# Layer norms by Newton columns and log(1+x) by a series inside a recurrence, its output tail reordered, side work packed anew

## The chip, the cores and the metric

The kernel runs on the 8 cores of one Trainium2 chip. Each core takes 4 of the 32 sequences of a batch (64 tokens each, 128 features) and shares nothing with the others. The time is that of the slowest core, in microseconds (us), and a figure for a kernel is the median of its runs. Engines: TensorE (PE, with its weight loads PEld), VectorE (DVE), ScalarE (ACT), GpSimd (POOL) and SyncE (SP), which issues the DMAs.

## The reference

Eight residual blocks in a row, each fed with a layer norm of x:

```
x = x + attention(ln(x), context)            # 16 heads
x = x + low_rank_ffn(ln(x))                  # gelu
x = x + recurrence(ln(x), context)           # 64 steps, one after another
x = x + experts_top1(ln(x))                  # 8 experts + 1 shared
x = x + mlstm(ln(x), context)                # log_sigmoid of a forget gate; layer norm by heads
x = x + quantised_conv_ffn(ln(x))
x = x + sampled_attention(ln(x), context)
x = x + experts_top2(ln(x))
ln(x) = (x - mean) / sqrt(var + 1e-5)        # over the 128 features
```

The recurrence, per step, with c and h the cell and hidden state:

```
gates = [x_t, attn] @ W_ih.T + b_ih + h @ W_hh.T + b_hh
c = sigmoid(f)*c + sigmoid(i)*tanh(g);  h = sigmoid(o)*tanh(c)
alpha = softmax((h @ Wq.T) . context)
attn = tanh([alpha @ context, h] @ Wout.T + b_out)     # also this step's output
```

## The kernel before

Features lie on the partitions, so a layer norm is a matmul with a centring matrix, a Square on ACT, a matmul with a matrix of 1/128 (which gives the variance of each token on all 128 partitions), a Sqrt on ACT, a RECIPROCAL on DVE over the whole tile and a product: `ln_tensor`, `ln_scalar`, `ln_vector` (L150 to L173).

The program has three parts. In the **head** (to 47.8 us) the packs of weights land and the first quarter of the tokens goes through attention and ffn. Then the **recurrence** runs 64 steps (`l_step_tensor`, `l_step_vector`, `l_step_scalar`). Its steps are a chain over three engines: gates (PE, L631, which needs the last step's `l_attn`), tanh (ACT, L693), cell (DVE, L674 to L676), tanh (ACT, L695), h (DVE, L679), scores (PE, L643), their maximum (DVE, L680), Exp (ACT, L697), transpose (DVE, L683), context (PE, L663, against `l_cw`, the context already projected by half of Wout), the sum with `l_hp` (h's own projection plus b_out, L648 and L681) on DVE (L688), a transpose (DVE, L689) and the last Tanh (ACT, L699). While it waits PE issues matmuls on zeros (`l_fill`, L625), 4 before the scores and 5 after the context. In the **tail** (from 415.4 us) the remaining blocks run for the second half of the tokens.

The other work of the first half of the tokens is laid **beside the recurrence**: each step has three places ("thirds") where an engine calls `meanwhile(3t)`, `meanwhile(3t+1)`, `meanwhile(3t+2)` and issues the side units that are due there. Third 0 stands, on DVE, behind L680 and L681; on ACT between the second tanh (L695) and Exp (L697); on PE ahead of the scores. Third 1 stands ahead of the context, third 2 at the step's end: on DVE behind L689, on ACT behind L699, on PE behind L663, where side work takes the place of the five fills. Which unit goes where is a table (`SLOTS`, `AT`, `early_slot`, `later_slot`): a norm takes 2 units, the experts 12 units in third 2 alone, the mLSTM 8 units in third 2 alone, the quantised ffn 9 units in thirds 0 and 2. The side work in the recurrence holds seven norms: two of part 1 of the early blocks (steps 9 and 12) and norm4, norm5, heads5, norm6, norm7 (steps 33, 46, 54, 55, 60), and one logarithm: `l5_scalar` takes Abs, Exp(-|f|), Ln(1+...) on ACT (L1084 to L1086, step 47).

ACT's functions lie in tables. Sqrt, Ln and Gelu are each not in the one that Exp and Tanh share, so the compiler puts an ACT_TABLE_LOAD ahead of each and another ahead of the next Exp or Tanh.

Of the kernel before, what the change touches and what calls it, by code (L numbers as in the profile page):

```python
# [76 lines left out]
def build(nc, w, mask, out):  # L77
    ctx = ExitStack()
    with ctx:
# [339 lines left out]
        def early_tensor(pe, part):  # L419
# [31 lines left out]
            for which in (1, 2):  # L451
                yield at + 1
                pe.wait_ge(x_done, done(part, which))
                yield from ln_tensor(pe, at + 1, 2 * part + which, x_bt[:, :, t0:t1], B * (t1 - t0))
                if part == 0:
                    a1_project_rest(pe, 3 + 2 * which)
                if which == 1:
                    yield from f2_tensor(pe, at + 3, part)
# [1368 lines left out]
```

## Time and profile before

| | us |
|---|---|
| median of 3 runs | 586.66 (585.77 to 587.26) |
| the profiled execution, its own time | 586.85 |
| its span on the slowest core (core 3) | 585.3 |
| spans of the 8 cores | 575.0 to 585.3 |
| recurrence (47.8 to 415.4 us of the span) | 367.6 |
| tail | 169.9 |

Busy shares of the span: PE 72%, DVE 49%, ACT 31%, POOL 6%. No engine is busy all the time; what sets the end is the chain that runs over the engines. The views used are the table of stretches (busy time and granted clock of TensorE by stretch), the timeline of single steps and the groups of instructions by line.

### The profile page before, as it was taken

To read this page: it belongs to the slowest core of one execution; us is meant where nothing else is said; L and a number is where in the kernel's file an instruction comes from. 1 tells how busy PE (TensorE), PEld (TensorE's weight loads), DVE (VectorE), ACT (ScalarE), POOL (GpSimd) and SP (SyncE) were. 2 spreads that over 40 slices of the span, in tenths; PEclk is the share of its full clock that TensorE was granted. 3 is DMA by queue.
4 is the path that set the end of the run, shared out by engine and by line. 5 is a ranking of instruction groups with operands and counts; after the bars stand their busy time and mean duration, and the time that the engine had idled before them with its cause. 6 is when DMAs were issued, how large, how long until landed. Compare 5 with 4: busy or idle time off the path is not lost.

```text
span 585.3 us, 17355 instructions; the slowest of 8 cores (575.0 to 585.3 us)
## 1 busy us (share of the span) xinstructions
PE 420.3 (72%) x7402; PEld 265.9 (45%) x7402; DVE 284.7 (49%) x1112; ACT 182.7 (31%) x596; POOL 35.5 (6%) x61
## 2 busy tenths in 40 slices
PE   3667876687768887678877984777698843464597
PEld 2555443353434443345543542443477722352366
DVE  1325546434455444565553545564545455334644
ACT  2044343443212222422234125323324333143011
POOL 1710006300020000000000000000000000000000
PEclk9977676667968999798995656677769555556889
DMA  8001322223320000000000000000000000000000
GB/s 239 12 2 38 79 88 62 62 63 77 108 64 2 3 2 3 3 2 3 2 2 2 1 3 2 2 1 3 1 0 3 1 1 0 1 2 1 1 1 9
DMA packets 3820, 13.92 MB, mean 24 GB/s; under 512 B 544, under 2 KB 672, under 8 KB 3488
## 3 DMA queue, kind: packets, MB, share of 16 engines
q1 hardware_dynamic: 3744, 12.82, 7.8%
q8 instruction: 59, 0.97, 0.7%
q14 instruction: 17, 0.14, 0.1%
HBM read 12.68 MB, written 0.13 MB: 22 GB/s over the span
## 4 chain that ended last, share of the span: by engine, by line
PE 50%; DVE 26%; ACT 16%; issue 6%; DMA 1%; DVEq 0%; SPq 0%; ACTq 0%
PE ps L625 9%; PE ps L631 4%; ACT l_p L697 4%; PE ps L643 4%; PE ps L804 4%; PE ps L663 3%; PE ps L813 3%; PE ps L791 3%; DVE l_pt L683 3%; ACT L165 3%; DVE l_nmax L680 2%; DVE ln_r L168 2%; PE ps L224 2%; DVE l_uv L674 2%; PE ps L617 2%
## 5 line engine op out<-in xcount | busy, mean ns | idle before, releaser
L625 PE MATMUL ps<-l_fill 128*128 128x384 bf16 x330 | 84.7, 394 | 1.6 <-DVE m_l L927 1.3
L625 PEld LDWEIGHTS ps<-l_fill 128*128 128x128 bf16 x330 | 30.6, 110 | 34.7 <-issue 23.9
L674 DVE SCALAR_TENSOR_TENSOR l_uv<-l_tt 128x64 f32<-128x64 f32 x64 | 16.0, 250 | 56.2 <-ACT l_tt L693 55.8
L699 ACT ACTIVATE l_attn<-l_yt 128x4 f32<-128x4 f32 x64 | 13.2, 205 | 86.2 <-DVE l_yt L689 86.2
L697 ACT ACTIVATE l_p<-ps,l_nmax 128x65 f32<-128x65 f32 x64 | 20.3, 317 | 56.9 <-DVE l_nmax L680 56.8
L643 PE MATMUL ps<-l_cq,l_hm 128*4 128x64 f32 x512 | 21.0, 239 | 23.4 <-DVE l_hm L679 23.2
L656 PE MATMUL ps<-l_sum,pack_lstm 128*4 128x1 f32 x512 | 13.7, 166 | 31.5 <-ACT l_p L697 31.3
L631 PE MATMUL ps<-pack_lstm,l_attn 128*4 128x128 f32 x504 | 31.1, 328 | 6.8 <-ACT l_attn L699 6.5
L617 PE MATMUL ps<-pack_lstm,xn 128*4 128x128 f32 x512 | 33.1, 342 | 0.0
L680 DVE TENSOR_REDUCE l_nmax<-ps 128x1 f32<-128x65 f32 x64 | 14.4, 225 | 36.5 <-PE ps L643 36.5
L168 DVE RECIPROCAL ln_r<-ln_r 128x132 f32<-128x132 f32 (+5 forms) x16 | 16.8, 1052 | 31.1 <-ACT ln_r L165 31.1
L693 ACT ACTIVATE l_tt<-ps 128x96 f32<-128x96 f32 x64 | 16.1, 251 | 49.3 <-PE ps L631 48.4
L656 PEld LDWEIGHTS ps<-l_sum,pack_lstm 128*4 128x4 f32 x512 | 7.2, 85 | 52.7 <-ACT l_p L697 52.6
L663 PE MATMUL ps<-l_cw,l_pt 128*4 128x32 f32 x1024 | 21.1, 206 | 11.3 <-DVE l_pt L683 7.5
L653 PE MATMUL ps<-pack_lstm,l_hm 128*4 128x128 f32 x504 | 28.9, 306 | 0.0
L695 ACT ACTIVATE l_tc<-l_ct 128x4 f32<-128x4 f32 x64 | 13.1, 205 | 50.3 <-DVE l_ct L676 50.3
L791 PE MATMUL ps<-mx_hid,pack_moe 128*128 128x132 f32 (+2 forms) x108 | 23.2, 343 | 4.5 <-DVE mx_hid L855 4.5
L804 PE MATMUL ps<-mx_xn,pack_moe 128*128 128x132 f32 (+2 forms) x108 | 26.1, 373 | 0.0
L683 DVE STREAM_TRANSPOSE l_pt<-l_p 128x64 f32<-128x64 f32 x64 | 15.6, 244 | 21.1 <-ACT l_p L697 20.6
L813 PE MATMUL ps<-mx_xw,pack_moe 128*128 128x132 f32 (+2 forms) x108 | 25.6, 367 | 0.0
L892 ACT ACTIVATE mx_th<-ps 128x264 f32<-128x264 f32 (+2 forms) x27 | 12.1, 450 | 39.8 <-PE ps L804 39.8
L688 DVE SCALAR_TENSOR_TENSOR l_y<-ps,l_rcp,l_hp 128x32 f32<-128x32 f32 x64 | 16.0, 250 | 15.6 <-PE ps L663 15.3
(311 smaller groups left out, 826.7 us busy)
## 6 DMA issues: line engine op xcount, KB each, us to landing
pack_moe<-in_moe SPq DMA_DIRECT2D x16, 433.0 KB, 3.5
pack_lstm<-in_lstm SPq DMA_DIRECT2D x1, 1586.5 KB, 13.7
pack_attn<-in_attn SPq DMA_DIRECT2D x1, 1048.5 KB, 8.6
pack_mid<-in_mid SPq DMA_DIRECT2D x2, 485.5 KB, 3.5
pack_mid<-in_mid SPq DMA_DIRECT2D x2, 485.0 KB, 3.6
pack_first<-in_first SPq DMA_DIRECT2D x1, 448.0 KB, 3.4
pack_ffn<-in_ffn SPq DMA_DIRECT2D x1, 402.5 KB, 9.7
out_x<-pack_first SPq DMA_DIRECT2D x1, 128.0 KB, 1.7
```

The lines of the kernel that those rows point to most:

```text
L168: begin(nc.vector.reciprocal(ln_r[:, 0:cols], ln_r[:, 0:cols]).wait_op(ln_std, n + 1, GE))
L617: nc.tensor.matmul(g[32 * j:32 * j + B], xn[:, t:TOK:T], w_x[:, j, :], start=True, stop=False)
L625: nc.tensor.matmul(ps[:, SC, 128:128 + FILL], l_fill16[:, 0:128], l_fill16[:, 0:FILL], start=True, stop=True)
L631: mm = nc.tensor.matmul(g[32 * j:32 * j + B], l_attn[:, t - 1, :], w_a[:, j, :], start=False, stop=True)
L643: mm = nc.tensor.matmul(score[32 * j:32 * j + B, 0:T], l_hm[:, cut(j, B)], l_cq[:, cut(j, T)], start=False, stop=True)
L653: nc.tensor.matmul(g[32 * j:32 * j + B], l_h, w_h[:, j, :], start=False, stop=False)
L663: mm = nc.tensor.matmul(ctxt[t % 2][32 * j:32 * j + B], l_pt[:, 32 * k:32 * k + B], l_cw[:, k, cut(j, 32)], start=k == 0, stop=k == 1)
L683: nc.vector.transpose(l_pt[:, :], l_p[:, 0:T]).wait_op(l_exp_ready, t + 1, GE).then_inc(l_pt_ready, 1)
L697: nc.scalar.activation(l_p[:, :], score, ACT.Exp, bias=l_nmax[:, :], accum_out=l_sum[:, :]).wait_op(l_max_ready, t + 1, GE).then_inc(l_exp ...
L791: mm = nc.tensor.matmul(ps[:, MIX_OUT, 0:cols], weight("down", e, k), mx_hid[i % 2][:, cut(k, cols)], start=i == 0 and k == 0, stop=i == l ...
L804: mm = nc.tensor.matmul(ps[:, GATE_BANK[i % 2], cut(k, cols)], weight("gate", e, k), mx_xn[:, 0:cols], start=True, stop=True)
L813: mm = nc.tensor.matmul(ps[:, up_bank[i % ahead], cut(k, cols)], weight("up", e, k), mx_xw[i % 2][:, 0:cols], start=True, stop=True)
```

## The change

**Norms.** The seven norms inside the recurrence get a new form (`lnc_tensor`, `lnc_scalar`, `lnc_vector`), in 5 units. The variance matmul is turned round, so that a token's variance stands once, as a column over 66 (or 64, 96) partitions by 2 (8 for the heads). DVE makes 1/sqrt of it by a guess from the bit pattern and two Newton steps, eight instructions; PE spreads the columns back over the partitions, ACT copies the result, DVE multiplies. The norms of the head and of the tail keep the old form.

**Logarithm.** For the first half DVE computes log(1+x) as a series in z = x/(2+x): 13 instructions in two units, in place of Ln.

**The step.** h is projected into 128 columns spread over 32 rows per sequence (`hpart`), DVE adds that to `l_cw` (which now holds b_out) into `l_ch`, and the context matmul runs on `l_ch`. Since the weights of the softmax sum to 1 after scaling, ctxt times 1/sum is the whole argument of the last Tanh, which ACT takes from PSUM with the scale `l_rcp`; one DVE transpose then gives `l_attn`. DVE's third 0 moves to a place ahead of the maximum. `FILL_AFTER` goes from 5 to 3.

**Packing.** Experts: 4 units in thirds 0 and 2, then 8 in third 2. mLSTM: 10 units in thirds 0 and 2. Early units from 18 on take every third. Separate tables serve the tail, with the old sizes. Some tiles of the sampled attention move into the shared buffer.

```diff
+        def lnc_tensor(pe, h, n, src, cols, centre="centre", mean="mean", groups=1):
+            size = cols // 2
+            nc.tensor.matmul(ps[:, LNB, 0:cols], v[centre], src, start=True, stop=True).then_inc(ln_centred, 1)
+            yield h + 1
+            pe.wait_ge(ln_squared, n + 1)
+            for i in range(2):
+                mm = nc.tensor.matmul(ps[0:size, LNB, 256 + groups * i:256 + groups * i + groups], ln_q[:, cut(i, size)], v[mean][:, 0:128:128 // groups],
+                                      start=True, stop=True)
+            mm.then_inc(ln_var, 1)
+            yield h + 3
+            pe.wait_ge(ln_std, n + 1)
+            for i in range(2):
+                for g in range(groups):
+                    y = lnc_y[0:size, groups * i + g:groups * i + g + 1].broadcast_to([size, 128 // groups])
+                    mm = nc.tensor.matmul(ps[cut(g, 128 // groups), LNB, 256 + size * i:256 + size * i + size], y, ident[0:size, 0:size], start=True, stop=True)
+            mm.then_inc(lnc_spread, 1)
+        def lnc_scalar(act, h, n, cols):
+            yield h
...
+            yield h + 3
+            nc.scalar.copy(ln_r[:, 0:cols], ps[:, LNB, 256:256 + cols]).wait_op(lnc_spread, lnc_index(n) + 1, GE).then_inc(lnc_copied, 1)
+        def lnc_vector(dve, h, n, cols, dst, eps, groups=1):
...
+            yield h + 2
+            begin(nc.vector.tensor_scalar(var, ps[0:size, LNB, 256:256 + 2 * groups], eps, None, ALU.add).wait_op(ln_var, n + 1, GE))
+            step(nc.vector.tensor_scalar(y.bitcast(I32), var.bitcast(I32), -0.5, GUESS, ALU.mult, ALU.add))
+            for k, (inner, outer) in enumerate(NEWTON):
+                step(nc.vector.tensor_tensor(t, y, var, ALU.mult))
+                step(nc.vector.scalar_tensor_tensor(t, t, inner, y, ALU.mult, ALU.mult))
+                ins = nc.vector.scalar_tensor_tensor(y, t, outer, y, ALU.add, ALU.mult)
...
+            yield h + 4
...
+            nc.vector.tensor_tensor(dst, c, r, ALU.mult).wait_op(lnc_copied, lnc_index(n) + 1, GE).then_inc(ln_done, 1)
...
-        L_TOTAL, FILL, FILL_BEFORE, FILL_AFTER = 72, 384, 4, 5
+        L_TOTAL, FILL, FILL_BEFORE, FILL_AFTER = 72, 384, 4, 3
...
-            for j in range(4):
-                mm = nc.tensor.matmul(hpart[t % 2][32 * j:32 * j + B], l_h, v["wout_h"][:, cut(j, 32)], start=True, stop=True)
+            for b in range(B):
+                mm = nc.tensor.matmul(hpart[t % 2][32 * b:32 * b + 32], l_h[:, b:b + 1].broadcast_to([128, 32]), v["wout_h"], start=True, stop=True)
...
+            meanwhile(3 * t)
             nc.vector.tensor_reduce(l_nmax[:, :], score, AX.X, ALU.max, negate=True).wait_op(l_scored, t + 1, GE).then_inc(l_max_ready, 1)
-            nc.vector.tensor_tensor(l_hp[:, :], hpart[t % 2], v["b_out"], ALU.add).wait_op(l_hp_ready, t + 1, GE).then_inc(l_hp_copied, 1)
-            meanwhile(3 * t)
+            nc.vector.tensor_tensor(l_ch[:, :, :], l_cw[:, :, :], spread(hpart[t % 2], 1, 2), ALU.add).wait_op(l_hp_ready, t + 1, GE).then_inc(l_ch_ready, 1)
...
-            nc.vector.scalar_tensor_tensor(l_y[:, :], ctxt[t % 2], l_rcp[:, :], l_hp[:, :], ALU.mult, ALU.add).wait_op(l_ctx_ready, t + 1, GE).then_inc(l_y_ready, 1)
-            nc.vector.transpose(l_yt[:, :], l_y[:, :]).wait_op(l_y_ready, t + 1, GE).then_inc(l_yt_ready, 1)
+            nc.vector.transpose(l_attn[:, t, :], l_y[:, :]).wait_op(l_y_ready, t + 1, GE).then_inc(l_attn_ready, 1)
...
-            nc.scalar.activation(l_attn[:, t, :], l_yt[:, 0:B], ACT.Tanh).wait_op(l_yt_ready, t + 1, GE).then_inc(l_attn_ready, 1)
+            act.wait_ge(l_rcp_ready, t + 1)
+            nc.scalar.activation(l_y[:, :], ctxt[t % 2], ACT.Tanh, scale=l_rcp[:, :]).wait_op(l_ctx_ready, t + 1, GE).then_inc(l_y_ready, 1)
...
+                step(nc.vector.tensor_tensor(fa, fa, z2, ALU.mult))
+                for k in range(5, 0, -1):
+                    step(nc.vector.scalar_tensor_tensor(fa, fa, SERIES[k], z2, ALU.add, ALU.mult))
```

Where the new norm stands: VectorE (DVE) at steps 45 and 46, norm5 of the side work. `l_pt` to `l_yt` and `l_uv` to `l_ct` are the recurrence's own. Before, ahead of the last sum of step 46:

```order
L683 STREAM_TRANSPOSE l_pt<-l_p 128x64
L684 RECIPROCAL l_rcp<-ps 128x1
L168 RECIPROCAL ln_r<-ln_r 128x132
L173 TENSOR_TENSOR l_xn<-ps,ln_r 128x4x33
L688 SCALAR_TENSOR_TENSOR l_y<-ps,l_rcp,l_hp 128x32
L689 STREAM_TRANSPOSE l_yt<-l_y 128x32
```

Now, from the end of step 45 to the cell of step 46:

```order
L747 STREAM_TRANSPOSE l_attn<-l_y 128x32
L210 TENSOR_SCALAR lnc_v<-ps 66x2
L211 TENSOR_SCALAR lnc_y<-lnc_v 66x2
L213 TENSOR_TENSOR lnc_t<-lnc_y,lnc_v 66x2
L214 SCALAR_TENSOR_TENSOR lnc_t<-lnc_t,lnc_y 66x2
L215 SCALAR_TENSOR_TENSOR lnc_y<-lnc_t,lnc_y 66x2
L213 TENSOR_TENSOR lnc_t<-lnc_y,lnc_v 66x2
L214 SCALAR_TENSOR_TENSOR lnc_t<-lnc_t,lnc_y 66x2
L215 SCALAR_TENSOR_TENSOR lnc_y<-lnc_t,lnc_y 66x2
L735 SCALAR_TENSOR_TENSOR l_uv<-l_tt 128x64
```

One wide RECIPROCAL in third 1 has become eight narrow instructions in third 2 of the step before; the product (L224) follows in third 1 of step 46.

TensorE (PE) over one step that carries no side work, from the context of the step before to the projection of h. Before:

```order
L663 MATMUL ps<-l_cw,l_pt 4x32 x8
L625 MATMUL ps<-l_fill 128x384 x5
L631 MATMUL ps<-pack_lstm,l_attn 4x128 x4
L617 MATMUL ps<-pack_lstm,xn 4x128 x4
L619 MATMUL ps<-l_bias,l_ones 4x128 x4
L625 MATMUL ps<-l_fill 128x384 x4
L640 MATMUL ps<-l_colmask,l_rowmask 32x65 x4
L643 MATMUL ps<-l_cq,l_hm 4x64 x4
L648 MATMUL ps<-pack_lstm,l_hm 4x32 x4
```

Now:

```order
L724 MATMUL ps<-l_ch,l_pt 4x32 x8
L686 MATMUL ps<-l_fill 128x384 x3
L692 MATMUL ps<-pack_lstm,l_attn 4x128 x4
L678 MATMUL ps<-pack_lstm,xn 4x128 x4
L680 MATMUL ps<-l_bias,l_ones 4x128 x4
L686 MATMUL ps<-l_fill 128x384 x4
L701 MATMUL ps<-l_colmask,l_rowmask 32x65 x4
L704 MATMUL ps<-l_cq,l_hm 4x64 x4
L709 MATMUL ps<-pack_lstm,l_hm 32x128 x4
```

Two fills are gone between the context and the next gates, and h's projection writes 32 rows by 128 columns where it wrote 4 by 32. Behind the last step of the recurrence the three compute engines have the same instructions in the same order as before.

## Rows read from the trace of the kernel before

**Rows 1.** Stretches: length, busy us (x instructions) by engine, PE clock, DMA, GB/s.

```profile
47.80:139.80 92.00, 68.92 (x1346) 39.02 (x1342) 46.03 (x186) 35.90 (x129) 17.19 (x24) 0.69 0.25 68
139.80:232.20 92.40, 71.80 (x1566) 36.74 (x1558) 45.68 (x229) 21.94 (x114) 3.38 (x4) 0.92 0.12 35
232.20:298.40 66.20, 52.79 (x1046) 33.42 (x1034) 37.67 (x169) 19.74 (x86) 0.00 (x0) 0.92 0.01 2
298.40:406.80 108.40, 80.21 (x1413) 45.28 (x1407) 54.34 (x238) 39.74 (x138) 0.00 (x0) 0.67 0.01 2
```

**Rows 2.** Timeline, undisturbed step 28: start us, us, instruction, idle time before, releaser.

```profile
209.15 0.40 PE L631 MATMUL ps<-pack_lstm,l_attn 128*4 128x128 f32 x8
...
209.62 0.25 ACT L693 ACTIVATE l_tt<-ps 128x96 f32<-128x96 f32 x1 [0.57 <-PE ps L631]
...
210.87 0.17 DVE L679 SCALAR_TENSOR_TENSOR l_hm<-l_ot,l_tc 128x4 f32<-128x4 f32 x1 [0.18 <-ACT l_tc L695]
...
211.45 0.23 DVE L680 TENSOR_REDUCE l_nmax<-ps 128x1 f32<-128x65 f32 x1 [0.42 <-PE ps L643]
...
212.15 0.24 DVE L683 STREAM_TRANSPOSE l_pt<-l_p 128x64 f32<-128x64 f32 x1 [0.37 <-ACT l_p L697]
...
212.45 0.30 PE L663 MATMUL ps<-l_cw,l_pt 128*4 128x32 f32 x16
...
212.76 0.97 PE L625 MATMUL ps<-l_fill 128*128 128x384 bf16 x5
212.82 0.25 DVE L688 SCALAR_TENSOR_TENSOR l_y<-ps,l_rcp,l_hp 128x32 f32<-128x32 f32 x1 [0.21 <-PE ps L663]
213.11 0.21 DVE L689 STREAM_TRANSPOSE l_yt<-l_y 128x32 f32<-128x32 f32 x1
...
213.66 0.40 PE L631 MATMUL ps<-pack_lstm,l_attn 128*4 128x128 f32 x8
```

**Rows 3.** Timeline of the norm at step 33, end of the step.

```profile
236.51 1.28 ACT L165 ACT_TABLE_LOAD   x1
...
237.81 0.37 ACT L165 ACTIVATE ln_r<-ps,eps_ln 128x132 f32<-128x132 f32 x1
...
238.20 1.28 ACT L693 ACT_TABLE_LOAD   x1
238.21 0.98 DVE L168 RECIPROCAL ln_r<-ln_r 128x132 f32<-128x132 f32 x1 [1.96 <-ACT ln_r L165]
```

**Rows 4.** Groups by line, 47.8 to 415.4 us: busy us, mean ns, idle before.

```profile
L697 ACT ACTIVATE l_p<-ps,l_nmax 128x65 f32<-128x65 f32 x64 | 20.3, 317 | 56.9 <-DVE l_nmax L680 56.8
...
L694 ACT ACTIVATE l_tt<-ps 128x32 f32<-128x32 f32 x64 | 12.3, 193 | 0.0
...
L165 ACT ACT_TABLE_LOAD x7 | 9.0, 1283 | 0.1
...
L855 DVE TENSOR_TENSOR mx_hid<-mx_th,ps 128x264 f32<-128x264 f32 x9 | 3.9, 429 | 1.1 <-PE ps L813 0.3
...
L1086 ACT ACT_TABLE_LOAD x1 | 1.3, 1283 | 0.0
```

**Rows 5.** Timeline of DVE, the expert choice at step 34: a chain of narrow instructions.

```profile
243.78 0.17 DVE L900 TENSOR_REDUCE m_best<-m_logits 66x2 f32<-66x16 f32 x1
243.98 0.17 DVE L901 TENSOR_TENSOR m_cand<-m_logits,m_best 66x16 f32<-66x16 f32 x1
```

**Rows 6.** Timeline of step 20, at the lower clock, no side work on PE.

```profile
170.89 0.61 PE L631 MATMUL ps<-pack_lstm,l_attn 128*4 128x128 f32 x8 [0.34 <-ACT l_attn L699]
...
175.31 1.78 PE L625 MATMUL ps<-l_fill 128*128 128x384 bf16 x5
...
177.02 0.61 PE L631 MATMUL ps<-pack_lstm,l_attn 128*4 128x128 f32 x8
```

**Rows 7.** Timeline of PE at step 38, one expert in third 2.

```profile
262.37 0.30 PE L663 MATMUL ps<-l_cw,l_pt 128*4 128x32 f32 x16
...
264.51 0.40 PE L631 MATMUL ps<-pack_lstm,l_attn 128*4 128x128 f32 x8
```

More of the change, by code:

```diff
@@ L630, in l_step_tensor @@
                 for j in range(4):
-                    mm = nc.tensor.matmul(g[32 * j:32 * j + B], l_attn[:, t - 1, :], w_a[:, j, :], start=False, stop=True)
+                    mm = nc.tensor.matmul(g[32 * j:32 * j + B], l_attn[:, t - 1, 0:B], w_a[:, j, :], start=False, stop=True)
                     if j == 0:
@@ L1084, in l5_scalar @@
             nc.scalar.activation(fa, f, ACT.Abs).wait_op(l5_gcopied, c + 1, GE).then_inc(l5_abs, 1)
-            nc.scalar.activation(fa, fa, ACT.Exp, scale=-1.0).wait_op(l5_abs, 3 * c + 1, GE).then_inc(l5_abs, 1)
-            nc.scalar.activation(fa, fa, ACT.Ln, bias=1.0).wait_op(l5_abs, 3 * c + 2, GE).then_inc(l5_abs, 1)
+            nc.scalar.activation(fa, fa, ACT.Exp, scale=-1.0).wait_op(l5_abs, 2 * c + 1, GE).then_inc(l5_abs, 1)
+            if c == 1:
+                nc.scalar.activation(fa, fa, ACT.Ln, bias=1.0).wait_op(l5_abs, 2 + 2, GE).then_inc(l5_abs, 1)
+            h0 += l5_late(c)
             for i in range(PAIRS):
@@ L1468, in build @@
         ALL, WIDE, LAST = (0, 1, 2), (0, 2), (2,)
-        NORM, AT = 2, {}
-        SLOTS = [0]
-        for stage, units, thirds in (("norm4", NORM, ALL), ("mix4", len(ITEMS) + 3, LAST), ("norm5", NORM, ALL), ("lstm5", 8, LAST), ("heads5", NORM, ALL),
-                                     ("norm6", NORM, ALL), ("ffn6", 9, WIDE), ("norm7", NORM, ALL), ("attn7", 20, ALL), ("norm8", NORM, ALL),
-                                     ("route8", ROUTE, ALL), ("mix8", len(ITEMS) + 2, WIDE)):
-            AT[stage] = len(SLOTS)
+        AT, SLOTS = [{}, {}], [0]
+        for stage, units, thirds, alone in (("norm4", 5, ALL, 2), ("mix4", 4, WIDE, 4), ("mix4 rest", len(ITEMS) - 1, LAST, len(ITEMS) - 1), ("norm5", 5, ALL, 2),
+                                            ("lstm5", 10, WIDE, 8), ("heads5", 5, ALL, 2), ("norm6", 5, ALL, 2), ("ffn6", 9, WIDE, 9), ("norm7", 5, ALL, 2)):
+            AT[0][stage] = len(SLOTS)
+            AT[1][stage] = sum(n for _, n in AT[1].values()) + 1, alone
             for _ in range(units):
                 SLOTS.append(next(s for s in range(SLOTS[-1] + 1, SLOTS[-1] + 4) if s % 3 in thirds))
+        AT[1] = {stage: first for stage, (first, _) in AT[1].items()}
+        SAMPLED, NORM8, ROUTE8 = 0, 0, 2
         def later_tensor(pe, c):
@@ L1532, in later_scalar, with norm @@
-            yield from ln_scalar(act, AT["norm7"], ln_index(c, 4), NB, eps_ln)
+            def norm(stage, which, cols, eps):
+                if c == 0:
+                    return lnc_scalar(act, AT[c][stage], ln_index(c, which), cols)
+                return ln_scalar(act, AT[c][stage], ln_index(c, which), cols, eps)
+            yield from norm("norm4", 0, na, eps_ln)
+            yield from mx_scalar(act, AT[c]["mix4"], c, False)
+            yield from norm("norm5", 1, na, eps_ln)
+            yield from l5_scalar(act, AT[c]["lstm5"], c)
@@ L1535, in sampled_tensor @@
+            yield from norm("heads5", 2, na, eps_head)
+            yield from norm("norm6", 3, na, eps_ln)
+            yield from b6_scalar(act, AT[c]["ffn6"], c)
+            yield from norm("norm7", 4, NB, eps_ln)
         def sampled_tensor(pe, c):
-            yield AT["attn7"]
-            yield from d7_tensor(pe, AT["attn7"], c)
+            yield SAMPLED
+            yield from d7_tensor(pe, SAMPLED, c)
         def last_tensor(pe):
-            yield AT["norm8"]
+            yield NORM8
```

177 lines of the change are left out of this document (110 added, 67 removed).

## The prediction

> **What bounds the kernel now.** I read the stretches first [rows 1]. The 64 steps of the recurrence take 367.6 us of a span of 585.3 (table of times), and behind the last step the three compute engines have the same instructions in the same order after the change. So the question is what a step costs. In the stretches PE is busy for 74 to 80% and DVE for half, so no engine is full; the reader should see instead that TensorE's granted clock is 0.92 in two stretches and 0.67 to 0.69 in the two that hold the norms. With levels of 0.5 and 1.0 a mean of 0.67 means that two thirds of 108.4 us, some 71 us, ran at the lower.
>
> Next, one undisturbed step [rows 2]: from L631 to L631 it takes 4.51 us, and every interval in it is an instruction or a hop between engines. Three measures matter below. Context to next gates (L663 to L631) is 1.21 us. DVE is free from the end of h (L679, 211.04) to the maximum (L680, 211.45), 0.41 us; what third 0 puts there now delays the maximum by whatever goes beyond 0.41. And from the maximum to the transpose behind Exp (L683) there are 0.70 us.
>
> 64 such steps would be 289 us; the recurrence takes 79 us more. That is what side work and the clock cost, and the norms hold the dearest part [rows 3]: ACT takes a table load, Sqrt and a second load, 236.51 to 239.48, 2.97 us in a row, and the gates' Tanh stands behind them. Last I looked at what decides whether a saving reaches the end: at a step with an expert in third 2, L663 to L631 is 2.14 us and PE runs all the way [rows 7], so there the chain of rows 2 is not what ends last.
>
> **Part 1, the loads that go.** There are seven Sqrt loads, and the Ln load, in the recurrence [rows 4], each with one back: 16 loads. Of the 2.97 us ACT idles some 0.5 anyway in an undisturbed step (the gates' Tanh waits 0.57 us, rows 2). The stall is 2.5 us, for Ln about the same (two loads of 1.28 and a short activation). 8 x 2.5 = 20.0 us off. The RECIPROCAL of 0.98 us runs beside the second load [rows 3] and is worth nothing by itself. Gelu keeps its two loads; they move from third 2 to third 0, ahead of Exp, and I take that at nothing, because in both places they stand in the chain.
>
> No idle time stands between a load and the activation behind it: the load at 236.51 ends where Sqrt begins, 0.02 us later [rows 3]. The Trainium skill, "ScalarE: Activation LUTs", section "What ACT_TABLE_LOAD costs", adds a drain of about 1.38 us to each 1.28 us load. By that the eight pairs would be worth 22 us more, and the kernel would come out near 542; the row has no room for such a drain, so I go by the row and give that time no chance.
>
> **Part 2, what the norms cost now.** Eight narrow instructions on DVE. The nearest are the expert choice's, 66 partitions by 2 to 16, which start 0.20 us apart [rows 5]: 8 x 0.20 = 1.6 us. Five norms have them in third 2, where DVE is free from the last transpose to the next cell, 0.8 us in the new step (0.05 to L692, 0.47 to the Tanh, its 0.25, a hop). They cost 0.8 each, 4.0. Two (norm4 at step 34, heads5 at step 52) have them in third 0: 1.6 - 0.4 = 1.2 each, 2.4. The turned variance matmul, the spreading matmuls, ACT's copy (about 0.28 beside 0.7 us of idle) and the product (0.3 in 0.4) are taken at nothing; uncovered they would be some 0.3 each, 2 us in all. Together 6.4 us on.
>
> DVE's narrow instructions take 0.17 us and start 0.20 apart [rows 5]. The Trainium skill, "VectorE: DVE Perf Modes", section "Rules for kernel authors", says of chained instructions to lower their number, since each pays its flush whether or not there is a semaphore. That speaks against trading one RECIPROCAL for eight instructions, and the trace agrees on the price per instruction.
>
> **Part 3, the series.** 5 instructions in third 2 of step 47, 1.0 - 0.8 = 0.2, and 8 in third 0 of step 48, 1.6 - 0.4 = 1.2: 1.4 us on.
>
> **Part 4, the tail of every step.** Before: hop 0.37, sum 0.25, hop, transpose 0.21, Tanh, hop, 1.21 in all [rows 2]. Now Tanh reads PSUM directly. The trace has no 128x32 Tanh with a scale from memory; the bounds are L694 (128x32, without one), 0.193, and L697 (128x65, with one), 0.317 [rows 4]. I take 0.29, near the second, since the operand is what differs from the first. 0.37 + 0.29 + 0.03 + 0.21 + 0.05 = 0.95, so 0.26 less. Three fills end in time: five take 0.97, each 0.155, so three end at 0.31 + 0.66 = 0.97, and the next matmul starts 0.07 before their end (as 213.66 against 213.73 in rows 2). The step becomes 4.25.
>
> Who gets it: steps whose third 2 is bound by the chain, 34 of 64 by my count of the timeline; the rest carry experts, attention rounds or ffn products on PE [rows 7] and get nothing. 34 x 0.26 = 8.8 us off. Of these the five or so at the lower clock with nothing but fills go by the fills instead: five fills take 1.78 and L631 follows their end [rows 6]. Two fewer are 0.64; the wider projection of h and the wider add give back 0.2. 5 x 0.4 = 2.0, on top of the 34.
>
> The new add, `l_ch`, 128x256, is like L855 (128x264, 0.43, rows 4). It starts 0.2 behind the maximum, ends at 0.63, and the transpose starts at 0.70. So it is covered with 0.07 us to spare at the full clock; without the cover, half as long again, it would cost 0.15 in every step that waits there, 9 us in 60.
>
> **Part 5, side work ahead of the maximum.** For work that needs no partner, a window of 0.41 replaces one of 0.38: nothing. But what waits for ACT or PE of the same third no longer runs beside Exp. That holds for the expert choice, now in third 0 of step 35 (7 instructions at the 0.20 of [rows 5], 1.4 - 0.4 = 1.0), and for three units of mLSTM and quantised ffn whose DVE part waits for ACT (0.6 each): 2.8 us on. The experts' own steps stay bound by PE.
>
> In the head one pack is 3% larger (96 of 3,269 columns) and a copy becomes an add of the same size; both at nothing.
>
> **Part 6, the clock.** A step with no side work on PE takes 4.51 at the full clock and 6.13 at the lower (170.89 to 177.02, [rows 6]), so a microsecond at the lower costs 0.26. Stalls shrink from 2.5 to about 1, so some of the 71 us of [rows 1] should go; how many no row tells. Bounds: none, and 45 us (12 us off). I take 8, so 2.1 us off, near the lower bound, since the narrow chains on DVE leave PE idle too.
>
> **Sum.** -20.0 + 6.4 + 1.4 - 8.8 - 2.0 + 2.8 - 2.1 = -22.3 us. The profiled execution (586.85) is 0.2 from the median (586.66), so the sum stands against the median: **564.4 us**.
>
> **Rivals.**
> *The clock comes back more.* If the stalls were what lowered it, most of 45 us returns: 10 us more, 554. For it: 0.67 in the stretch with five stalls against 0.92 with one [rows 1]. Against: the first stretch has only two norms and 0.69.
> *The cover is too thin.* `l_ch` overruns its 0.07 us, by 0.15 in 60 steps, 9 us, giving 573. For it: a margin of one hop, with h's projection four times as wide ahead of it. Against: the 0.43 of L855.
> *The loads stay.* If the compiler placed loads by another rule though Sqrt and Ln are gone, 14 to 16 would remain: 584, hardly different from before.
> *Slower, by the fills.* In the undisturbed steps (14 to 32, 61 to 63) fills keep PE busy. With 7 in place of 9 the clock could fall there; such a step then takes 5.7 (6.1 less 0.4) in place of 4.25, and 21 of them are 30 us: 594. It decides from 16 steps on (22.3 / 1.45). For it: the fills are a large part of PE's work. Against: two fills fewer (0.31) and a wider projection (0.16 more) in a step shorter by 0.26 leave PE 0.11 us less idle time per step than it has, and the stretch of the experts' steps, which go without the five fills, kept a clock of 0.92 [rows 1].
>
> **How the numbers follow.** Forecast 0.66, clock 0.14, thin cover 0.13, loads stay 0.02, slower 0.05. From 552 to 574 lie the forecast with its bounds, the thin cover and most of the clock's case, a little over 8 in 10. A measurement of this kernel tells 0.3% (1.8 us) from no change; faster by more 0.94, within 0.01, slower 0.05.
>
> **What would show it.** Undisturbed step of 4.25 and a Tanh of 0.29; table loads in the recurrence down to two Gelu ones; narrow chains of 1.6 us with the cell or the maximum right behind; `l_ch` over before Exp's accumulator is read; the second stretch still at 0.92 or more. Wrong it would be if the maximum waited often for DVE's side work, if L717 or L724 waited for `l_ch`, or if the fill steps lost the clock.

## The result, and the profile after

| | us |
|---|---|
| the changed kernel, median of 4 runs | 557.13 (555.45 to 558.41) |
| the kernel before, beside it | 586.29 (585.77 to 587.26) |
| ratio | 0.9496, 95% interval 0.9473 to 0.9518 |
| the profiled execution, its own time | 556.84 |
| its span on the slowest core (core 4) | 555.3 |
| spans of the 8 cores | 545.8 to 555.3 |

One of the four runs of e7 below (569.04 us) fell in a slower state of the chip, in which one die lags behind the other, and is left out of its median.

The forecast was 564.4 with a range of 552 to 574: the range held, and the change gave 29.2 us where the sum said 22.3. The rest of this text is about those 7 us, and about whether the 22 came from where the sum put them.

The same stretches as [rows 1], of the kernel after, core 4 (length, busy us and instructions by engine, TensorE's clock, DMA, GB/s):

```profile
47.67:133.74 86.07, 65.92 (x1352) 39.84 (x1348) 47.27 (x186) 31.63 (x124) 17.19 (x24) 0.76 0.25 72
133.74:221.62 87.88, 70.33 (x1534) 37.17 (x1526) 46.87 (x210) 23.49 (x114) 3.38 (x4) 0.93 0.14 38
221.62:283.09 61.47, 51.03 (x1051) 33.98 (x1039) 38.28 (x165) 18.91 (x83) 0.00 (x0) 1.00 0.01 2
283.09:379.71 96.62, 79.56 (x1436) 49.07 (x1424) 56.24 (x259) 27.86 (x127) 0.00 (x0) 0.70 0.01 2
```

The stretches are 6, 5, 5 and 12 us shorter, and three of the four have more of the full clock: 0.76 for 0.69, 1.00 for 0.92, 0.70 for 0.67. These are single cores (3 and 4); by the means of the eight cores the stretches are 5.4, 5.7, 4.1 and 13.1 us shorter, with 0.76 for 0.71, 0.95 for 0.93, 0.97 for 0.91 and 0.73 for 0.69. With two levels, a stretch's time at the lower one is length x 2 x (1 - clock).

The undisturbed step 28, beside [rows 2] (timeline: start us, us, instruction, idle time before, releaser):

```profile
199.85 0.40 PE L692 MATMUL ps<-pack_lstm,l_attn 128*4 128x128 f32 x8
...
200.31 0.25 ACT L751 ACTIVATE l_tt<-ps 128x96 f32<-128x96 f32 x1 [0.77 <-PE ps L692]
...
202.15 0.23 DVE L742 TENSOR_REDUCE l_nmax<-ps 128x1 f32<-128x65 f32 x1 [0.42 <-PE ps L704]
202.37 0.42 DVE L743 TENSOR_TENSOR l_ch<-l_cw,ps 128x256 f32<-128x256 f32 x1
...
202.62 0.19 ACT L755 ACTIVATION_READ_ACCUMULATOR l_p<-ps,l_nmax 128x1 f32 x1
202.85 0.24 DVE L744 STREAM_TRANSPOSE l_pt<-l_p 128x64 f32<-128x64 f32 x1
...
203.15 0.30 PE L724 MATMUL ps<-l_ch,l_pt 128*4 128x32 f32 x16
...
203.46 0.65 PE L686 MATMUL ps<-l_fill 128*128 128x384 bf16 x3
203.52 0.29 ACT L758 ACTIVATE l_y<-ps,l_rcp 128x32 f32<-128x32 f32 x1 [0.71 <-PE ps L724]
203.84 0.21 DVE L747 STREAM_TRANSPOSE l_attn<-l_y 128x32 f32<-128x32 f32 x1 [0.53 <-ACT l_y L758]
...
204.11 0.40 PE L692 MATMUL ps<-pack_lstm,l_attn 128*4 128x128 f32 x8
```

L692 to L692 is 4.26 us. L724 to L692 is 0.96, where it was 1.21. The new add, 0.42 us, ends at 202.79; Exp's accumulator is read until 202.81 and the transpose starts at 202.85. So the add is covered, by a hair.

Groups of the recurrence (47.8 to 385 us: busy us, mean ns, idle before), beside [rows 4]:

```profile
L758 ACT ACTIVATE l_y<-ps,l_rcp 128x32 f32<-128x32 f32 x63 | 18.1, 287 | 45.1 <-PE ps L724 44.1 <-DVE l_rcp L745 1.0
...
L752 ACT ACTIVATE l_tt<-ps 128x32 f32<-128x32 f32 x64 | 12.3, 192 | 0.0
...
L204 ACT COPY ln_r<-ps 128x132 f32<-128x132 f32 (+2 forms) x7 | 2.0, 282 | 1.8 <-PE ps L197 1.8
...
L463 ACT ACT_TABLE_LOAD x1 | 1.3, 1283 | 0.0
L755 ACT ACT_TABLE_LOAD x1 | 1.3, 1283 | 0.0
```

The scaled Tanh (L758) takes 287 ns. Two table loads are left, the one for Gelu and the one back from it. A Newton chain in the third place (steps 53 and 54, DVE, with the gates' Tanh on ACT):

```profile
334.81 0.11 DVE L210 TENSOR_SCALAR lnc_v<-ps 66x2 f32<-66x2 f32 x1
334.96 0.17 DVE L211 TENSOR_SCALAR lnc_y<-lnc_v 66x2 int32<-66x2 int32 x1
...
335.41 0.25 ACT L751 ACTIVATE l_tt<-ps 128x96 f32<-128x96 f32 x1 [0.77 <-PE ps L692]
...
336.11 0.16 DVE L215 SCALAR_TENSOR_TENSOR lnc_y<-lnc_t,lnc_y 66x2 f32<-66x2 f32 x1
336.19 0.21 DVE L735 SCALAR_TENSOR_TENSOR l_uv<-l_tt 128x64 f32<-128x64 f32 x1
```

Eight instructions, 0.19 us apart. The cell (L735) starts 0.78 us behind the start of the gates' Tanh (335.41) where an undisturbed step has 0.29: the chain costs 0.5 us. In the first place (step 34) the chain stands between h and the maximum:

```profile
227.13 0.17 DVE L740 SCALAR_TENSOR_TENSOR l_hm<-l_ot,l_tc 128x4 f32<-128x4 f32 x1 [0.18 <-ACT l_tc L753]
...
228.63 0.21 DVE L742 TENSOR_REDUCE l_nmax<-ps 128x1 f32<-128x65 f32 x1
```

That is 1.50 us where an undisturbed step has 0.59 (201.56 to 202.15): 0.9 us late.

### The profile page after: what moved, and what is told of

Read it like the earlier page. It is cut to its first block, busy times and chain, and to the rows that moved or that the text cites. A ratio compares the mean times of both kernels' runs of the same rounds, so it can differ in the third digit from the quotient of the medians.

```text
span 555.3 us, 17277 instructions; the slowest of 8 cores (545.8 to 555.3 us)
## 1 busy us (share of the span) xinstructions
PE 410.4 (74%) x7394; PEld 269.2 (48%) x7394; DVE 289.9 (52%) x1109; ACT 167.4 (30%) x579; POOL 35.5 (6%) x61
## 4 chain that ended last, share of the span: by engine, by line
PE 46%; DVE 30%; ACT 15%; issue 7%; DMA 2%; DVEq 0%; SPq 0%; ACTq 0%
PE ps L686 5%; PE ps L692 4%; PE ps L724 4%; ACT l_p L755 4%; PE ps L872 3%; PE ps L863 3%; PE ps L850 3%; PE ps L704 3%; DVE l_pt L744 3%; DVE l_uv L735 3%; DVE l_tt L736 2%; DVE l_ct L737 2%; ACT l_tt L751 2%; ACT l_tc L753 2%; DVE l_nmax L742 2%
## 5 line engine op out<-in xcount | busy, mean ns | idle before, releaser
L686 PE MATMUL ps<-l_fill 128*128 128x384 bf16 x268 | 66.0, 371 | 2.0 <-DVE m_l L986 1.3
L735 DVE SCALAR_TENSOR_TENSOR l_uv<-l_tt 128x64 f32<-128x64 f32 x64 | 16.3, 255 | 42.9 <-ACT l_tt L751 42.5
L686 PEld LDWEIGHTS ps<-l_fill 128*128 128x128 bf16 x268 | 22.6, 105 | 24.9 <-issue 14.8
L758 ACT ACTIVATE l_y<-ps,l_rcp 128x32 f32<-128x32 f32 x64 | 18.4, 287 | 45.8 <-PE ps L724 44.8
L747 DVE STREAM_TRANSPOSE l_attn<-l_y 128x32 f32<-128x32 f32 x64 | 13.5, 211 | 34.2 <-ACT l_y L758 34.2
L692 PE MATMUL ps<-pack_lstm,l_attn 128*4 128x128 f32 x504 | 29.8, 316 | 1.4 <-DVE l_attn L747 1.0
L678 PE MATMUL ps<-pack_lstm,xn 128*4 128x128 f32 x512 | 30.7, 320 | 0.0
L709 PE MATMUL ps<-pack_lstm,l_hm 128*32 128x128 f32 x512 | 30.2, 313 | 0.0
L753 ACT ACTIVATE l_tc<-l_ct 128x4 f32<-128x4 f32 x64 | 13.1, 205 | 52.8 <-DVE l_ct L737 52.8
L743 DVE TENSOR_TENSOR l_ch<-l_cw,ps 128x256 f32<-128x256 f32 x64 | 26.8, 420 | 2.8 <-PE ps L709 2.8
L863 PE MATMUL ps<-mx_xn,pack_moe 128*128 128x132 f32 (+2 forms) x108 | 24.7, 358 | 0.0
L724 PE MATMUL ps<-l_ch,l_pt 128*4 128x32 f32 x1024 | 20.9, 205 | 4.7
```

What stands on the lines that cost most here:

```text
L678: nc.tensor.matmul(g[32 * j:32 * j + B], xn[:, t:TOK:T], w_x[:, j, :], start=True, stop=False)
L686: nc.tensor.matmul(ps[:, SC, 128:128 + FILL], l_fill16[:, 0:128], l_fill16[:, 0:FILL], start=True, stop=True)
L692: mm = nc.tensor.matmul(g[32 * j:32 * j + B], l_attn[:, t - 1, 0:B], w_a[:, j, :], start=False, stop=True)
L709: mm = nc.tensor.matmul(hpart[t % 2][32 * b:32 * b + 32], l_h[:, b:b + 1].broadcast_to([128, 32]), v["wout_h"], start=True, stop=True)
L724: mm = nc.tensor.matmul(ctxt[t % 2][32 * j:32 * j + B], l_pt[:, 32 * k:32 * k + B], l_ch[:, k, cut(j, 32)], start=k == 0, stop=k == 1)
L735: nc.vector.scalar_tensor_tensor(l_uv[:, :, :], l_tt[:, 0:2, :], 1.0, l_tt[:, 2:5:2, :], ALU.add, ALU.mult).wait_op(l_tanh_ready, t + 1, G ...
```

## The experiments

Two kinds of figure stand beside each time. Both are means of the eight cores in the one profiled execution: their span, which is steadier than that of the slowest core, and, over steps 0 to 62, their length and the time in them at the lower clock. "Behind" and "ahead" are the two places of DVE's first third of side work, behind or ahead of the maximum; "fills" are the matmuls on zeros.

| kernel | median us | mean span | steps 0 to 62 | of it at the lower clock |
|---|---|---|---|---|
| before | 586.3 to 586.9 | 581.2 | 361.4 | 145.5 |
| e10: before, 3 fills behind the context | 585.8 | 581.4 | 363.4 | 169.0 |
| e13: before, DVE's side work ahead of the maximum | 584.4 | 578.7 | 360.3 | 143.5 |
| e12: before, new step, side work behind | 576.5 | 569.7 | 351.3 | 122.7 |
| e5: before, new step, side work ahead | 568.7 | 564.6 | 347.2 | 114.8 |
| e1: after, old norms | 566.5 | 562.1 | 344.8 | 107.7 |
| e2: after, with Ln | 558.4 | 554.1 | 336.2 | 117.1 |
| after | 557.1 | 550.5 | 332.6 | 104.9 |
| e4: after, experts in the third place | 557.7 | 550.3 | 331.6 | 98.9 |
| e6: after, side work behind | 570.2 | 565.1 | 347.1 | 127.8 |
| e3: after, 5 fills behind the context | 560.0 | 553.5 | 336.5 | 88.5 |
| e7: after, 2 and 1 fills | 564.3 | 560.0 | 341.4 | 199.4 |
| e9: after, fills beside every unit | 556.5 | 549.3 | 332.1 | 62.0 |
| e15: after, fills beside chosen units | 552.6 | 547.3 | 328.3 | 70.1 |

The cores of one execution differ widely in the last column (79 to 117 us in the kernel after), so a difference of less than some 10 us there says little. The large ones hold over all executions: the mean clock of the whole program is 0.76 before, 0.74 in e10, 0.78 in e12, 0.79 in e5, e1 and after, and 0.71 in e7, each over all its runs.

**The norms alone.** Two theories stood against each other: that the stalls of the table loads are what lowers TensorE's clock (part 6 of the prediction counted on it), and the rival that the clock comes back for another reason. The edit is made for PE, DVE and ACT, in the early and in the later blocks; this is the one for PE in the later blocks:

```diff
-                if c == 0:
-                    yield from lnc_tensor(pe, at, ln_index(c, which), src, cols, *weights, groups=NH if which == 2 else 1)
-                else:
-                    yield from ln_tensor(pe, at, ln_index(c, which), src, cols, *weights)
+                yield from ln_tensor(pe, at, ln_index(c, which), src, cols, *weights)
```

> The kernel after, but the seven norms of the recurrence take the old form (Sqrt on ScalarE, RECIPROCAL on VectorE), in the places that the new form has. First theory (the stalls of the table loads are what lowered TensorE's clock): seven stalls of 2.5 us come back, 17.5, the Newton chains go, some 4.4 by the trace of after, so +13; and most of the 40 us at the lower clock that the change had removed come back, some 30 us at 0.26, +8: about 578 us. Rival (the clock came back for another reason, the shorter step or the new packing): time at the lower clock stays near 105 us, and the time is about 570 us.

566.47 us, ratio 0.9677 (0.963 to 0.9724). The stretches at either end:

```profile
46.98:137.21 90.23, 69.18 (x1352) 40.14 (x1340) 47.24 (x172) 37.09 (x128) 17.19 (x24) 0.72 0.23 69
...
289.37:391.00 101.63, 77.02 (x1412) 46.18 (x1400) 56.25 (x231) 38.86 (x136) 0.00 (x0) 0.76 0.01 2
```

All seven stalls are back, four of them in the last stretch, and it has a clock of 0.76 on this core, where the kernel after had 0.70 (0.74 and 0.73 by the means of the cores). Time at the lower clock is 107.7 us against 104.9, where the first theory expected some 30 us more. It is refuted: the stalls, put back in place of the Newton chains, hardly change the clock. The norms are worth 9.3 us by the medians and 11.6 by the mean spans (each median is known to some 2 us), against 17.5 - 6.4 = 11.1 in the sum.

**The step alone.** In the kernel before, only the new step (`hpart`, `l_ch`, the last Tanh from PSUM, 3 fills, DVE's first place of side work ahead of the maximum), with the tiles of the sampled attention in the shared buffer as in the kernel after.

> The kernel before with only the new step (h's projection folded into the context operand, ScalarE's last Tanh from PSUM, 3 fills behind the context, VectorE's first place of side work ahead of the maximum); norms, logarithm and packing stay as before. By part 4 of the prediction: -10.8 us, give or take 1.5, so 575.5, with the time at the lower clock in the recurrence within 10 us of the 145 of before, if the stalls set the clock. Rival (the new step itself brings the clock back, since it leaves TensorE less idle time): lower-clock time near 110 us and 568 us or less.

568.71 us, ratio 0.9703 (0.967 to 0.9736). Its stretches, on core 2:

```profile
47.23:136.78 89.55, 68.28 (x1338) 40.07 (x1334) 47.49 (x172) 37.05 (x129) 17.20 (x24) 0.71 0.23 69
136.78:223.49 86.71, 68.69 (x1534) 36.78 (x1526) 47.09 (x210) 23.53 (x115) 3.38 (x4) 0.94 0.13 38
223.49:288.69 65.20, 54.70 (x1046) 35.39 (x1034) 38.28 (x157) 21.60 (x85) 0.00 (x0) 0.92 0.01 2
288.69:390.77 102.08, 73.73 (x1413) 44.43 (x1401) 55.06 (x221) 41.43 (x138) 0.00 (x0) 0.77 0.01 2
```

Here is most of the missing time. The old norms are all there, and the last stretch has 0.77 where [rows 1] had 0.67 (0.73 and 0.69 by the means of the cores). The step gives 17.8 us, not 10.8, and takes 31 of the 40 us at the lower clock away. Not all of it is won in the recurrence: steps 0 to 62 are 14.2 us shorter (361.4 to 347.2), and of the 16.6 us in the mean span 2.5 lie behind step 63 (172.6 to 170.1), where the instructions are those of before.

**Which part of the step?** First the fills, alone, in the kernel before (`FILL_AFTER` from 5 to 3):

> The kernel before with 3 fills behind the context in place of 5, nothing else. By part 4's terms only the five or so steps that go by the fills at the lower clock gain, 0.6 each: 583 us, with the undisturbed step at 4.51. Rival a (two fills fewer are what takes the 31 us at the lower clock away that the new step took away): 576 to 579 us. Rival b (fills keep the clock, and with 7 in a step of 4.51 us it falls): over 588 us.

585.84 us, ratio 0.9985 (0.9975 to 0.9995): hardly anything, and the lower-clock time rises to 169.0. The undisturbed step stays near 4.5 (step 28: 4.47 to 4.60 over the cores). The one at the lower clock (step 20, here on core 0) goes from 6.13 to 5.49 as the terms said:

```profile
168.64 0.61 PE L631 MATMUL ps<-pack_lstm,l_attn 128*4 128x128 f32 x8 [0.34 <-ACT l_attn L699]
...
173.06 1.14 PE L625 MATMUL ps<-l_fill 128*128 128x384 bf16 x3
174.13 0.61 PE L631 MATMUL ps<-pack_lstm,l_attn 128*4 128x128 f32 x8
```

But more time is spent at the lower clock. So the fills are not it.

Then the place of DVE's side work: ahead of the maximum in the kernel before, and behind it in the step alone. Both move one line:

```diff
+            meanwhile(3 * t)
             nc.vector.tensor_reduce(l_nmax[:, :], score, AX.X, ALU.max, negate=True).wait_op(l_scored, t + 1, GE).then_inc(l_max_ready, 1)
...
-            meanwhile(3 * t)
```

> The kernel before with VectorE's first place of side work ahead of the maximum, nothing else. By part 5 of the prediction a window of 0.41 us takes the place of one of 0.38, worth nothing for work that needs no partner, up to 0.6 in the few units that wait for ScalarE: 586 to 588 us. Rival (the place by itself is what brought the clock back in the step-alone run): 578 to 582 us, with lower-clock time in the recurrence near 115 us in place of 145.

584.36 us, ratio 0.9981 (0.9952 to 1.0009): not to be told from nothing, with 143.5 us at the lower clock. In the old step the two places are worth the same, within 3 us.

> The kernel before with the new step but VectorE's first place of side work behind the maximum and the new add (the run with the step alone had it ahead). Theory from the run with the place moved back in the kernel after (+13 us): the new add (0.42 us) fills the window between maximum and transpose, so that each side instruction there lies on the path, 0.4 us more per step that has one (some 12 early steps, 4 of the quantised ffn), and the clock falls with it: 574 to 578 us, against 568.7 for the step with the place ahead. Rival (only the narrow chains of the new norms suffer behind the maximum, and this kernel has none): 568 to 570 us.

576.51 us, ratio 0.9817 (0.9784 to 0.9849). In the new step they are not: 7.8 us lie between behind and ahead by the medians, 5.1 by the mean spans. One step shows why. DVE at step 18, side work ahead of the maximum (e5):

```profile
156.26 0.17 DVE L680 SCALAR_TENSOR_TENSOR l_hm<-l_ot,l_tc 128x4 f32<-128x4 f32 x1 [0.18 <-ACT l_tc L693]
156.34 0.69 DVE L1281 TENSOR_TENSOR shared<-ps,pack_mid 128x512 f32<-128x512 f32 x1
156.94 0.22 DVE L682 TENSOR_REDUCE l_nmax<-ps 128x1 f32<-128x65 f32 x1
157.07 0.41 DVE L683 TENSOR_TENSOR l_ch<-l_cw,ps 128x256 f32<-128x256 f32 x1
157.63 0.24 DVE L684 STREAM_TRANSPOSE l_pt<-l_p 128x64 f32<-128x64 f32 x1
```

and behind it (e12):

```profile
158.79 0.17 DVE L680 SCALAR_TENSOR_TENSOR l_hm<-l_ot,l_tc 128x4 f32<-128x4 f32 x1 [0.18 <-ACT l_tc L693]
159.37 0.23 DVE L681 TENSOR_REDUCE l_nmax<-ps 128x1 f32<-128x65 f32 x1 [0.42 <-PE ps L644]
159.59 0.42 DVE L682 TENSOR_TENSOR l_ch<-l_cw,ps 128x256 f32<-128x256 f32 x1
159.93 0.68 DVE L1281 TENSOR_TENSOR shared<-ps,pack_mid 128x512 f32<-128x512 f32 x1
160.53 0.23 DVE L684 STREAM_TRANSPOSE l_pt<-l_p 128x64 f32<-128x64 f32 x1
```

The same 0.68 us of side work. Ahead, it fills the 0.42 us in which DVE waits for the scores anyway, and h to transpose is 1.37 us. Behind, those 0.42 stay idle, and the add has used up the time beside Exp; h to transpose is 1.74, and the step 4.71 in place of 4.35. The add closed one window, so the work had to go to the other. In the kernel after, where narrow chains stand in that place too, it is moved back:

> The kernel after with VectorE's first place of side work back behind the maximum and the new add, as before the change. By part 5 of the prediction the place ahead of the maximum costs 2.8 us: about 554. Rival: the place is worth nothing, or helps, since behind the maximum the work stands ahead of the transpose that needs only Exp: 557 to 560 us.

570.19 us, ratio 0.9712 (0.9697 to 0.9728), 13 us slower than after, with 23 us more at the lower clock. How the 13 divide between the narrow chains, the rest of the side work and the clock was not tried. The expectation had the sign wrong; it weighed the place without the add.

**Fills and the clock.** Five fills, as before, in the kernel after:

> The kernel after with 5 fills behind the context, as before the change, in place of 3. By part 4 of the prediction five fills (0.97 us) end later than the new tail: the undisturbed step goes back to about 4.5 us, 34 steps x 0.26 = 8.8, and the steps at the lower clock get 0.6 longer: 568 to 571 us. First theory on the clock (the step being shorter is what brings it back): time at the lower clock in the recurrence rises from 105 us towards 145. Rival (more fills keep the clock): it falls below 105 us and the time stays under 565 us.

560.03 us, ratio 0.9544 (0.9499 to 0.9589). The undisturbed step is 4.52 us on every core, as part 4 had it, yet the kernel loses only 2.9 us where the terms gave 11 to 14. The lower-clock time falls to 88.5 instead of rising towards 145, which speaks against the shorter step as what brought the clock back. And fewer, 2 and 1:

> The kernel after with 2 fills ahead of the scores and 1 behind the context, in place of 4 and 3. It tests the prediction's slower rival. If the fills are what holds the clock in the undisturbed steps (14 to 32 and 61 to 63), these steps go from 4.26 to about 5.4 us and the kernel to 580 us or more, with the second stretch's clock far under 0.92. If they do little, the clock stays where it is and the time is 555 to 558 us.

564.28 us, ratio 0.9647 (0.9598 to 0.9696), 7.2 us slower than after by the medians and 9.5 by the mean spans. The second stretch, and TensorE in step 20:

```profile
133.04:223.94 90.90, 73.46 (x1468) 36.21 (x1460) 45.95 (x210) 23.50 (x115) 3.38 (x4) 0.68 0.12 36
```

```profile
164.15 0.61 PE L692 MATMUL ps<-pack_lstm,l_attn 128*4 128x128 f32 x8
...
168.15 0.50 PE L686 MATMUL ps<-l_fill 128*128 128x384 bf16 x1
168.87 0.61 PE L692 MATMUL ps<-pack_lstm,l_attn 128*4 128x128 f32 x8 [0.22 <-DVE l_attn L747]
```

The clock does fall without the fills, from 0.93 to 0.68. But a step wholly at the lower clock then takes only 4.72 us, where 5.4 were expected, and 0.46 more than at the full one (4.26), because L692 no longer waits for fills. In the kernel after, such a step (20, with all its fills) takes 5.55:

```profile
164.26 0.61 PE L692 MATMUL ps<-pack_lstm,l_attn 128*4 128x128 f32 x8
...
168.74 1.14 PE L686 MATMUL ps<-l_fill 128*128 128x384 bf16 x3
169.81 0.61 PE L692 MATMUL ps<-pack_lstm,l_attn 128*4 128x128 f32 x8
```

So in this step a microsecond at the lower clock costs (6.13 - 4.52) / 6.13 = 0.26 with 9 fills, (5.55 - 4.26) / 5.55 = 0.23 with 7, and 0.46 / 4.72 = 0.10 with 3. A large part of its price is the fills that are there to avoid it. "TensorE: Matmul & The Clock Gate" of the Trainium skill, section "HAM oscillation — how this bites in real kernels", takes half of the throttled time as the penalty. By that this kernel would be 47 us slower than the one after (94.5 us more at the lower clock). It is 7.2 to 9.5 slower, and here the measurement decides: of the chain that ends last in this second stretch, TensorE's instructions are 37%, and the rest is on the other engines or in waits.

**The logarithm, and the packing.** The first with Abs, Exp and Ln on ACT again; the second with `("mix4", 4, LAST, 4)` for `("mix4", 4, WIDE, 4)`.

> The kernel after, but the one logarithm of the recurrence is taken by ScalarE's Ln again. By the prediction's own terms the stall of 2.5 us stands against 1.4 us of series, so +1.1, and a few us at the lower clock, +0.3 to 0.8: 558 to 559 us, and step 47 longer by two table loads. Rival: the series costs as much as the loads, because its first units wait for ScalarE's Abs in the same place: 556 to 557 us.

558.42 us, ratio 0.9529 (0.9491 to 0.9568): 1.3 slower than after, where the terms said 1.1; by itself that is inside the intervals, and the mean spans say 3.6. One stall goes here with 12 us more at the lower clock, where seven went with 3: neither is clear of the differences between cores.

> The kernel after with the first four expert units in the third place only, like the other eight, in place of places 0 and 2. By part 5 of the prediction the expert choice ahead of the maximum costs 1.0 us, which returns; but the four units then take four steps in place of two, which holds each of them to a step that TensorE already bounds (5.44 us): 556 to 559 us. Rival (side work is worth spreading): 555 or less.

557.69 us, ratio 0.9508 (0.9474 to 0.9542): no difference from after, as expected.

**A faster version.** The steps that have a unit of TensorE in the first place go without the fills ahead of the scores. The first try gave them 3:

```diff
-            if not pending(3 * t):
-                l_fill(FILL_BEFORE)
+            l_fill(3 if pending(3 * t) else FILL_BEFORE)
```

> The kernel after with 3 fills ahead of the scores also in the steps that have a side unit there, where it has none. If TensorE's idle time in those steps is what lowers the clock, as the run with fewer fills suggests, time at the lower clock falls below 105 us and the kernel gains 2 to 6 us: 551 to 555. Rival: the fills delay the scores where side work on TensorE is already long, and the clock stays: 558 to 562 us.

556.47 us, ratio 0.9483 (0.9466 to 0.95). 43 us less at the lower clock and nothing gained: step 50 went from 5.89 to 7.31 us, step 0 from 4.48 to 5.42 (means of the cores), where the unit on TensorE is long and the fills push the scores back. So these were left out:

```diff
             if not pending(3 * t):
                 l_fill(FILL_BEFORE)
+            elif t not in (0, 3, 5, 49, 50, 51):
+                l_fill(3)
```

> The kernel after with 3 fills ahead of the scores in the steps that have a side unit of TensorE there, except in steps 0, 3, 5, 49, 50 and 51. The run with fills in all of them took 43 us off the time at the lower clock and only 0.7 us off the kernel; by its steps it won 6.2 us in fourteen steps and lost about as much in those with long units on TensorE. Leaving these out should keep the gain: 551 to 554 us. Rival (the clock is bought by those very fills, or the losses move elsewhere): 556 to 558 us.

552.59 us (552.29 to 555.77), ratio 0.9432 (0.9405 to 0.9459), 4.5 us less than after by the medians and 3.2 by the mean spans. Its stretches, on core 1:

```profile
47.85:138.11 90.26, 73.04 (x1380) 43.11 (x1372) 47.34 (x186) 32.00 (x125) 17.19 (x24) 0.75 0.25 69
138.11:223.91 85.80, 68.40 (x1540) 36.25 (x1528) 46.99 (x210) 23.54 (x115) 3.38 (x4) 0.96 0.14 39
223.91:285.47 61.56, 51.99 (x1057) 34.39 (x1045) 38.30 (x165) 18.93 (x83) 0.00 (x0) 1.00 0.01 2
285.47:377.22 91.75, 75.98 (x1463) 45.69 (x1451) 56.43 (x259) 28.11 (x127) 0.00 (x0) 0.83 0.01 3
```

The last stretch has 0.83 in place of 0.70 and is 4.9 us shorter, the first 4.2 us longer, on the single cores shown. By the means of the cores the last is 2.5 us shorter (0.83 for 0.73) and the first 0.8 shorter.

## Why the prediction came out as it did

The runs split the 29.3 us between the median of before beside e5 (586.48) and that of after; the series is e2 against after, the packing what is left between e5 and e1. Each difference is uncertain by some 2 to 3 us. The new step is e5, which has the side work ahead of the maximum.

| | in the sum | by the medians | by the mean spans |
|---|---|---|---|
| new step, with the place ahead (part 4) | -10.8 | -17.8 | -16.6 |
| norms (parts 1 and 2) | -11.1 | -9.3 | -11.6 |
| series (parts 1 and 3) | -1.1 | -1.3 | -3.6 |
| packing (part 5) | +2.8 | -0.9 | +1.1 |
| clock (part 6) | -2.1 | in the rows above | in the rows above |

*Part 1, the loads.* They went, and with the Newton chains the price holds: by the mean spans 11.6 us for seven norms, against 11.1. No drain behind a load showed up; the 542 us which that would have given is 15 us away.

*Part 2, the chains.* Their pace was right (0.19 to 0.20 us each). Their cost was put a little high: 0.5 in the third place for 0.8, 0.9 in the first for 1.2.

*Part 4, the tail of the step.* 4.26 us for 4.25, Tanh 0.287 for 0.29, the fills in time, the add covered. The step at the lower clock fell by 0.58 us; 0.66 was forecast. What isn't in part 4 is what the new step does to the clock. Without the clock (0.18 us for each of the 30.7 us at the lower level that e5 has fewer, 5.5) the new step gave 8.7 of its 14.2 us in steps 0 to 62, close to the 8.8 of the 34 steps; the 2.0 for the steps that go by the fills are themselves a matter of the clock.

*Part 6, the clock, is the step that failed,* in its reason and its size. It took 8 us fewer at the lower clock, because stalls shrink. There are 40.6 fewer; e1 shows 2.8 of them with the norms, and e5 31 with the step. What they are worth can be estimated by comparing the same step on the eight cores, which run the same instructions at different clocks: 0.18 us per us before and 0.19 after, pooled over the steps. So the clock cost some 26.3 us before and 20.0 after, 6.3 gained where the sum had 2.1. This price is not a constant of the kernel: the same comparison gives 0.13 (e7, e13) to 0.25 (e3) in the other runs. The price of 0.26, taken from one step with nothing but fills, was too high as a mean, and the amount much too low. What in the new step does it stays open: the shorter tail leaves TensorE idle for less time (0.26 us), the projection keeps it busy for 0.16 us more, and no run separates the two. The comparison of e10 with e12 (the same number of fills and the same place of the side work, 169.0 and 122.7 us) only shows that the new step does it and not its fills. e3 speaks against the shorter length as the only cause: its undisturbed step is as long as before, 4.52 us with nine fills, and has the new projection, and 88.5 us are at the lower clock; but its steps without fills are still the shorter ones.

*The sum over the recurrence.* Steps 0 to 62 are 28.8 us shorter by the means of the cores. Without the clock's 6.3 that is 22.5, where the sum has 20.2. So the clock explains 4.2 of the 6.5 us that the recurrence gave beyond the sum; the other 2.3 are no more than the uncertainty of the rows above.

*Part 5.* For work that needs no partner the place ahead of the maximum was rightly put equal to the old one (e13), but only the old step's window behind the maximum made them equal: with the new add, that window is gone. With the place left behind, the new step gave 10.2 us by the medians (e12, against 586.70), and 17.8 with the place ahead. The 2.8 us for units that wait there hardly came: packing gained 0.9 by the medians and cost 1.1 by the mean spans, and e4 found nothing to win back at the expert choice.

*The tail of the program.* It counted as unchanged. Behind step 63 the cores took 172.6 us on the mean before and 170.0 after. Before, five cores took 173.4 to 174.0 and three 170.2 to 170.6; after, all took 169.2 to 171.3, with the same instructions in the same order. e10 and e13, in which nothing of the tail is touched either, had 170.6 and 170.5. So these 2.6 us can't be put down to the change. The longer tail also occurs behind the new step: e15 has 172.6 to 172.8 us on five cores, e4 172.7 to 173.1 on three. The clock's time at the lower level is not longer on such cores (before: 112.8 to 119.5 us of the tail, against 112.6 to 116.1 on the other three), but it falls elsewhere: four of the five are at the lower clock for 10.2 us some 140 us behind step 63, the other three for 6.8. That goes with the longer time; it is not shown to cause it.

*The rivals.* The clock that comes back more is what happened, and its 554 us were nearer than the forecast. Its reason was wrong as well, since it too blamed the stalls. The thin cover: an overrun only at the lower clock, where the add waits for the projection (step 20: it starts 0.43 us behind the maximum, at 167.78, in place of 0.22, and the transpose starts 0.10 us behind the end of Exp's accumulator in place of 0.04). The loads went. The slower case needed a clock that falls in the undisturbed steps with 7 fills; it stayed at 0.93 in the second stretch. e7 shows that such a fall exists at 3 fills, and that even then the kernel is 7 to 10 us slower, not 30.

## What to carry to other kernels

Count what an edit does to TensorE's clock apart from what it saves, and get the price of the clock by comparing the same piece of work on several cores, not from one step. When an edit fills an idle window of an engine, look for what else lived in that window: here an add of 0.42 us made a line's place worth 8 and 13 us (medians of e12 and e6) that had been worth nothing. In this kernel matmuls on zeros paid in steps where TensorE waits, and cost in those where it is the one waited for (e9, e15); their places are chosen step by step. And look at a part that no edit touched: here the tail of the program moved by 2.6 us between two profiled executions.

## What the runs showed of the hardware

With 9, 7 and 3 fills in a step of this recurrence (before, after, e7, step 20), a microsecond at TensorE's lower clock cost 0.26, 0.23 and 0.10 us of the step. A Tanh of 128x32 from PSUM took 0.287 us with a scale from memory and 0.192 without. Seven stalls on ScalarE in place of seven Newton chains on VectorE left the time at the lower clock as it was (107.7 against 104.9 us), while the new step with the same number of fills moved it by 46 (e10 against e12).
